# Row degrees from the column matmuls instead of VectorE row sums, in a two-layer graph kernel

### Which function is being tuned?

```python
keep = (u >= 0.1)
x1 = layernorm(x + adj @ (x * keep / 0.9))
deg = clip(sum(adj, axis=1) + 1.0, 1.0, None)
h_neigh = (adj @ x1 + x1) / deg
z = concat([x1, h_neigh], axis=1) @ W + b
o = relu(z)
o = o / max(norm(o), 1e-12)
return layernorm(x1 + o)
```

### What does the change do?

VectorE no longer sums rows. The first feature of x1 is replaced by 1.0 in `feats` (the true value goes to `lead`), so that the first row of the layer 2 product is the degree. The weights of the first feature are subtracted from the other rows of W, which undoes the replacement; the bias takes the place of the first row of the own weights, so the add of the bias goes. That this is exact rests on the features of x1 summing to zero in each row. `w_par` has one more column, and `times_w` gets one more matmul with one moving column behind each of its matmuls, into `DEG`; `turn_back` loses its eight one-column matmuls. `normalise` takes the degree from `DEG`. The operands of the closing part are double buffered, results lie in `agg2` and are stored from there in longer runs, and in the second closing pair `times_w` stands after its first block instead of after all three.

```diff
...
-            for n, (i, j, slot, used, added) in enumerate(loads):
+            for n, (i, j, slot, used) in enumerate(loads):
                 if staged and slot >= SLOTS - STAGE:
                     sp.wait_ge(xd_ready, 2 * CHUNKS)
                     staged = False
                 if used:
                     sp.wait_ge(block_used, used)
-                if added:
-                    sp.wait_ge(summed, added)
...
-                    sp.dma_start(bias[:, :], b.partition_broadcast(P)).then_inc(const_loaded, 16)
+                        sp.dma_start(w_par[agg:agg + D, par, 0:D], w[D:2 * D, :]).then_inc(w_loaded, 16)
+                        sp.dma_start(w_par[own:own + D, par, 0:D], w[D:2 * D, :]).then_inc(w_loaded, 16)
+                        sp.dma_start(w_par[own:own + D, par, D:2 * D], w[0:D, :]).then_inc(w_loaded, 16)
+                    sp.dma_start(w_lead[:, 0, :], w[D, :].partition_broadcast(P)).then_inc(w_loaded, 16)
+                    sp.dma_start(w_lead[:, 1, :], w[0, :].partition_broadcast(P)).then_inc(w_loaded, 16)
+                if n == 8 + NB:
+
+                    sp.wait_ge(w_shifted, 5)
+                    for par in range(2):
+                        own = (1 - par) * D
+                        sp.dma_start(w_par[own:own + 1, par, D:2 * D], b.unsqueeze(0)).then_inc(bias_loaded, 16)
...
+            act.wait_ge(stored, 16 * PAIRS)
...
+            def shift_weights():
+
+                dve.wait_ge(consts_made, 1)
+                for half in range(2):
+                    nc.vector.memset(w_par[half * D:half * D + 1, :, 2 * D:], 1.0).then_inc(w_shifted, 1)
+                dve.wait_ge(w_loaded, 8 * 16)
+                lead2 = w_lead[:, 0, :].unsqueeze(1).to_broadcast([P, 2, D])
+                nc.vector.tensor_tensor(w_par[:, :, 0:D], w_par[:, :, 0:D], lead2, ALU.subtract).then_inc(w_shifted, 1)
+                for par in range(2):
+                    own = slice((1 - par) * D, (2 - par) * D)
+                    nc.vector.tensor_tensor(w_par[own, par, D:2 * D], w_par[own, par, D:2 * D], w_lead[own, 1, :],
+                                            ALU.subtract).then_inc(w_shifted, 1)
...
-                agg = NAT[:, 0:TPB * D].rearrange("p (t d) -> p t d", d=D)
+                agg = NAT.rearrange("p (t d) -> p t d", d=D)
                 dve.wait_ge(nat_done, k + 1)
                 dve.wait_ge(xd_ready, 2 * CHUNKS)
                 if k >= 1:
                     dve.wait_ge(x1_ready, k)
-                then(nc.vector.tensor_tensor(h, agg, feats[:, tiles, D:2 * D], ALU.add))
-                then(nc.vector.tensor_scalar(rdeg[:, tiles], NAT[:, TPB * D:TPB * D + TPB], 1.0, 1.0,
-                                             ALU.add, ALU.max))
-                nc.vector.reciprocal(rdeg[:, tiles], rdeg[:, tiles]).then_inc(nat_read, 1)
+                nc.vector.tensor_tensor(h, agg, feats[:, tiles, D:2 * D], ALU.add).then_inc(nat_read, 1)
+                dve.wait_ge(nat_read, k + 1)
+                then(nc.vector.memset(feats[:, tiles, D:D + 1], 1.0))
                 centre_and_square(h, squares, stat[:, 0, 0:TPB], TPB)
                 nc.vector.tensor_scalar(stat[:, 2, 0:TPB], stat[:, 0, 0:TPB], 1.0 / D, LN_EPS, ALU.mult,
                                         ALU.add).then_inc(ln_var, 1)
                 dve.wait_ge(ln_std, k + 1)
                 then(nc.vector.reciprocal(stat[:, 5, 0:TPB], stat[:, 3, 0:TPB]))
-                nc.vector.tensor_tensor(feats[:, tiles, D:2 * D], h, wide(stat[:, 5, 0:TPB], TPB),
+                then(nc.vector.tensor_tensor(lead[:, tiles], h[:, :, 0], stat[:, 5, 0:TPB], ALU.mult))
+                nc.vector.tensor_tensor(feats[:, tiles, D + 1:2 * D], h[:, :, 1:D],
+                                        stat[:, 5, 0:TPB].unsqueeze(2).to_broadcast([P, TPB, D - 1]),
...
-                        vs = [next(use) for _ in range(len(blocks_of(k, ev)))]
                         add_column(ev[1], ev[2])
-                        if ev[0] == "CU":
-                            add_rows(vs[-1])
-                    else:
-                        add_rows(next(use))
                     if k == 0 and e in XU_AFTER:
                         mask(1 + XU_AFTER.index(e))
-                fold_rows(k)
+                if k == 0:
+                    shift_weights()
...
-                own = feats[:, tiles, D:2 * D]
+                own = feats[:, tiles, D + 1:2 * D]
                 dve.wait_ge(z_done, q + 1)
                 if q >= 1:
                     dve.wait_ge(result_ready, q)
-                then(nc.vector.tensor_tensor(rows_work, z[:, :, 0:D], wide(rdeg[:, tiles], PT), ALU.mult))
+                nc.vector.tensor_scalar(stat[:, 7, :], DEG, 1.0, None, ALU.max).then_inc(deg_read, 1)
+                dve.wait_ge(deg_read, q + 1)
+                then(nc.vector.reciprocal(stat[:, 7, :], stat[:, 7, :]))
+                then(nc.vector.tensor_tensor(rows_work, z[:, :, 0:D], wide(stat[:, 7, :], PT), ALU.mult))
                 nc.vector.tensor_tensor(rows_work, z[:, :, D:2 * D], rows_work, ALU.add).then_inc(z_read, 1)
                 dve.wait_ge(z_read, q + 1)
-                then(nc.vector.tensor_tensor(rows_work, rows_work,
-                                             bias[:, :].unsqueeze(1).to_broadcast([P, PT, D]), ALU.add))
...
-                then(nc.vector.tensor_tensor(rows_work, rows_work, own, ALU.add))
+                then(nc.vector.tensor_tensor(rows_work[:, :, 0], rows_work[:, :, 0], lead[:, tiles], ALU.add))
+                then(nc.vector.tensor_tensor(rows_work[:, :, 1:D], rows_work[:, :, 1:D], own, ALU.add))
...
+            def close_columns(q):
+
+                g, m = grouped[0], order[q]
                 dve.wait_ge(block_used, group_end[g])
                 dve.wait_ge(col_out, grouped_in_steps)
                 dve.wait_ge(low_out, NB - 1)
+                if q >= 2:
+                    dve.wait_ge(z_done, q - 1)
+                nc.vector.tensor_tensor(operands[q % 2][0:D, 0, :], COL[g % 2][0:D, :], agg2[0:D, m, :],
+                                        ALU.add).then_inc(agg_ready, 1)
+                nc.vector.tensor_tensor(operands[q % 2][D:2 * D, 1, :], COL[g % 2][D:2 * D, :],
+                                        agg2[D:2 * D, m, :], ALU.add).then_inc(agg_ready, 1)
+                grouped[0] += 1
...
-                        nc.tensor.matmul(NAT[h * D:(h + 1) * D, c * D:(c + 1) * D], agg1[:, nodes],
-                                         ident_two[:, :], start=True, stop=True)
-                pe.wait_ge(folded, k + 1)
-                for c in range(TPB):
-                    for h in range(2):
-                        nodes = slice(c * P + h * D, c * P + (h + 1) * D)
-                        done = nc.tensor.matmul(NAT[h * D:(h + 1) * D, TPB * D + c:TPB * D + c + 1],
-                                                sums_folded[:, nodes], ones[:, :], start=True, stop=True)
+                        done = nc.tensor.matmul(NAT[h * D:(h + 1) * D, c * D:(c + 1) * D], agg1[:, nodes],
+                                                ident_two[:, :], start=True, stop=True)
                 done.then_inc(nat_done, 1)
...
+                if q >= 1:
+                    pe.wait_ge(deg_read, q)
+                else:
+                    pe.wait_ge(nat_read, NB)
                 for par in range(2):
                     for c in range(TPB):
                         for h in range(2):
                             nodes = slice(c * P + h * D, c * P + (h + 1) * D)
-                            done = nc.tensor.matmul(psum[h * D:(h + 1) * D, 2 * (q % 2) + par, c * P:(c + 1) * P],
-                                                    operands[:, par, nodes],
-                                                    w_par[:, par, :], start=True, stop=True)
+                            nc.tensor.matmul(psum[h * D:(h + 1) * D, 2 * (q % 2) + par, c * P:(c + 1) * P],
+                                                    operands[q % 2][:, par, nodes],
+                                                    w_par[:, par, 0:2 * D], start=True, stop=True)
+                            done = nc.tensor.matmul(DEG[h * D:(h + 1) * D, par * TPB + c:par * TPB + c + 1],
+                                                    operands[q % 2][:, par, nodes],
+                                                    w_par[:, par, 2 * D:], start=True, stop=True)
                 done.then_inc(z_done, 1)
...
-                    if ended < 2 <= ended + len(pair):
+                    due = 1 if q == SHORT else 2
+                    if ended < due <= ended + len(pair):
...
```

More of the change, by code:

```diff
@@ L40 @@
 STAGE = 4
+SHORT = 1
 XU_AFTER = (2, 4, 6)
@@ L115, in plan @@
     last = {b: n for n, b in enumerate(order)}
-    free_at, sums_at, loads_in = [0] * SLOTS, [0] * SLOTS, [0] * SLOTS
-    held, uses, loads, sums, met = {}, [], [], 0, set()
+    free_at, loads_in = [0] * SLOTS, [0] * SLOTS
+    held, uses, loads = {}, [], []
     for group in groups:
@@ L123, in plan @@
```

(80 more changed lines are left out.)

### Where does the old version spend its time?

How to read it: one execution, slowest core, us unless ns; L and a number is a source line. 1 busy time by engine, 2 the same in 40 slices (tenths; PEclk the granted TensorE clock), 3 DMA queues, 4 the chain that set the end, 5 groups by cost and what they waited for, 6 DMA issues and landing times.

```text
span 986.3 us, 11838 instructions
## 1 busy us (share of the span) xinstructions
PE 932.9 (95%) x4992; PEld 336.6 (34%) x4992; DVE 741.1 (75%) x621; ACT 49.6 (5%) x97; POOL 1.8 (0%) x10
## 2 busy tenths in 40 slices
PE   5779899999999999999999999999999999998993
PEld 1122225433333333333333333333333333344441
DVE  4789999999997969596774865837747795818777
ACT  2100000000000000000000000000000000012111
POOL 0000000000000000000000000000000000000000
PEclk9899999999999999999999999999999999999997
DMA  9999999999999899988999989699799877989941
GB/s 364 408 422 420 421 421 412 375 407 386 401 355 406 315 404 372 423 335 336 418 357 414 361 322 418 269 400 401 293 383 422 316 267 285 316 336 362 421 153 28
DMA packets 57669, 353.23 MB, mean 358 GB/s; under 512 B 14352, under 2 KB 14352, under 8 KB 15376
## 3 DMA queue, kind: packets, MB, share of 16 engines
q1 hardware_dynamic: 49296, 350.38, 88.8%
q10 hardware_dynamic: 8320, 2.10, 0.9%
HBM read 350.36 MB, written 2.10 MB: 357 GB/s over the span
## 4 chain that ended last, share of the span: by engine, by line
PE 78%; DMA 10%; DVE 9%; issue 1%; SPq 1%; ACT 0%; DVEq 0%
PE psum L545 51%; PE psum L554 23%; DMA adj_slots<-in_adj 8%; DVE sums L376 4%; DMA adj_slots<-in_u 2%; PE psum L648 1%; SPq L254 1%; PE psum L633 1%; PE psum L602 1%; PE psum L568 1%; PE psum L574 1%; DVE sums L372 0%; SPq L241 0%; DVE sums L383 0%; DVE feats L465 0%
## 5 line engine op out<-in xcount | busy, mean ns | idle before, releaser
L545 PE MATMUL psum<-adj_slots,feats 128*64 128x512 f32 x2048 | 679.1, 601 | 34.0 <-DMA adj_slots<-in_adj 24.0
L376 DVE TENSOR_TENSOR sums<-sums,adj_slots 128x2048 f32<-128x2048 f32 x224 | 513.0, 2290 | 25.9 <-DMA adj_slots<-in_adj 8.1
L602 PE MATMUL psum<-adj_slots,feats 128*64 128x512 f32 x960 | 420.8, 593 | 0.0
L545 PEld LDWEIGHTS psum<-adj_slots,feats 128*64 128x64 f32 x2048 | 214.3, 138 | 459.1 <-issue 383.9
L554 PE MATMUL psum<-adj_slots,feats 128*64 128x512 f32 x1088 | 254.7, 592 | 0.2 <-DVE feats L416 0.2
L554 PEld LDWEIGHTS psum<-adj_slots,feats 128*64 128x64 f32 x1088 | 82.9, 137 | 152.2 <-issue 149.2
L602 PEld LDWEIGHTS psum<-adj_slots,feats 128*64 128x64 f32 x960 | 130.4, 137 | 0.4
L431 DVE TENSOR_TENSOR agg<-psum,agg 128x512 f32<-128x512 f32 (+1 forms) x49 | 33.8, 689 | 121.4 <-PE psum L554 108.7
L372 DVE TENSOR_TENSOR sums<-adj_slots 128x2048 f32<-128x2048 f32 x16 | 36.7, 2293 | 6.7 <-DMA adj_slots<-in_adj 4.9
L299 ACT COPY agg<-psum 128x512 f32<-128x512 f32 x16 | 9.4, 586 | 588.9 <-PE psum L545 462.0
L407 DVE TENSOR_TENSOR sums_folded<-psum,feats 128x256 f32<-128x256 f32 x16 | 6.8, 422 | 39.4 <-PE psum L574 39.4
(11 more groups left out here) (47 smaller groups left out, 174.2 us busy)
## 6 DMA issues: line engine op xcount, KB each, us to landing
adj_slots<-in_adj SPq DMA_DIRECT2D x330, 1024.0 KB, 8.5
adj_slots<-in_x SPq DMA_DIRECT2D x4, 512.0 KB, 14.8
adj_slots<-in_u SPq DMA_DIRECT2D x4, 512.0 KB, 15.5
out<-feats ACTq DMA_DIRECT2D x8, 256.0 KB, 4.7
w_par<-in_w SPq DMA_DIRECT2D x6, 16.0 KB, 17.1
bias<-in_b SPq DMA_DIRECT2D x1, 32.0 KB, 14.0
```

The source lines that it names most:

```text
L376: nc.vector.tensor_tensor(sums[:, :, :], sums[:, :, :], blk, ALU.add).then_inc(summed, 1)
L545: yield nc.tensor.matmul(UP[k % 2][h * D:(h + 1) * D, :], feats[:, v.j * TPB + t, 0:D], blk[:, t, :], start=not seen[h], stop=not todo[h])
L602: done = nc.tensor.matmul(LOW[k % 2], feats[:, v.j * TPB + t, D:2 * D], adj_slots[:, v.slot, t, :], start=not lows, stop=lows == lows_todo ...
```

### How long did it take before?

| | |
|---|---|
| time, median of 3 | 989.32 us (989.18 to 989.48) |
| profiled execution, its own time | 988.07 us |
| its span | 986.3 us |
| TensorE busy | 932.9 us (95%) |
| VectorE busy | 741.1 us (75%) |
| HBM read and written | 350.36 MB, 2.10 MB |
| chain that ended last | PE 78%, DMA 10%, DVE 9% |

### What was expected?

Transfers bound the kernel to about 124 us, VectorE's slot releases to 190, PE from 200 us on. Row sums -4, turns -6, times_w +16, earlier place and stores -2 turn 989.3 into about 993, set to 992 us, range 980 to 997.

### Did it help?

The kernel now needs 0.55% less time.

The changed kernel takes 983.76 us (median of 4 runs, 983.62 to 983.93) against 989.25 us (989.02 to 989.48) before: a ratio of 0.9945, 95% interval 0.9927 to 0.9962. It is faster by 5.5 us; I had forecast a loss of about 3 us. The profiled execution of the changed kernel has a span of 981.9 us, 4.4 less than the one of before; the latter, at 988.07 us, was 1.2 us faster than the median of its kernel, and so the traces show 1.1 us less of a gain than the medians.

The account below looks back on a forecast made before the run.

Parts of the forecast that it names:

- the price of the one-column matmuls in `times_w`: In the closing part: each times_w call grows from 1.75 to about 4 us, plus 16 us over seven calls.
- The row that I had measured such a price on: Second closing pair, one block alone in one half: 23 records take 6.17 us, 8 of them about 0.4 each, twice the price.
- My own second term: In the turns: removing the degree matmuls saves 0.4 us a turn, about 6 us in all.
- My sum of 993 us: Whole kernel: 989.3 - 4 - 6 + 16 - 2, about 993 us, then set to 992.
- Row sums off the critical path: Before about 190 us: taking about 550 us of row sums off VectorE frees little, 4 us allowed.
- The matmuls taken out of the turns: In the turns: PE loses 256 records of degree matmuls, 0.4 us a turn, about 6 us in all.
- The earlier place of the first times_w: In the closing part: together with the longer store runs it gives back about 2 us.
- The strongest way to the other side: In times_w: halves keep overlapping, calls grow under 1 us, about 982 us; faster by over 0.2% was given 0.34.

### Why was the prediction wrong?

**The main cause of the measured outcome.** The one-column matmuls cost no more in their new place than in the old one. With eight of them alone put back into each turn of the steps, where TensorE sets the time, the kernel takes 990.16 us instead of 983.76: taking them out gained 6.4 us. With the new ones of seven calls of `times_w` left out it takes 977.40 us: putting them there cost 6.4 us. The two cancel, and the kernel keeps its other gains. One is the row sums: with them alone put back it takes 987.17 us, 3.4 us more. The other is the reordered closing part: in the traces it is 2.5 us longer although its calls of `times_w` grew by 6.4, so the rest of it became 3.9 us shorter; how much of this is the earlier place of the first `times_w` and how much the buffers and stores was not separated. The costs of single changes do not add up to the 5.5 us measured (6.4 + 3.4 + 7.1 - 6.4 = 10.5, the 7.1 being the earlier place taken back); the kernel with the earlier place taken back has a wait of 4.1 us where the kernel before had 2.7, and a loss of clock of about 3.3 us that the trace of the kernel before does not have. What else makes up the difference was not traced.

**The step that failed** was the price of the one-column matmuls in `times_w`. I argued that a product and the one-column matmul behind it share a half of the output, so that the next half's product has to wait for both, and that a call would grow from 1.75 to about 4 us, 16 us over seven calls. It grew to 2.66 us, 6.4 us over seven calls: this one term is off by 9.6 us. The next half's product does not wait. In the timeline of the changed kernel two products and two one-column matmuls take 0.34 us together; and with all sixteen one-column matmuls written behind the products the kernel took 983.77 us, the products 1.74 us as without them and the one-column matmuls 0.88. So each adds 0.055 us to the call and breaks no overlap. A price of about 4 us is that of products that follow one another in the same half: with the loops turned round, so that four products in a row go to one half, a call took 4.3 us and the kernel 997.02 us. The row that I had measured such a price on, a block all of whose matmuls go to one half, was of this kind and not a stream in which the halves alternate. My own second term had the right price: 0.4 us for the eight one-column matmuls of a turn is 0.05 us each.

My sum of 993 us without that error is 983.4 us, within half a microsecond of the measured time, and that is in part luck. In the traces the transfers' stage gave 3.1 us where I had put 4, the turns 5.1 where I had put 6, the closing part besides its calls 3.9 where I had put 2, and the first 190 us lost 1.3 where I had put nothing.

Why the records of products and one-column matmuls do not start in the order written is open. Each half may work through its own matmuls in the order written, beside the other; their steps fit this, 0.34 us for a product and its one-column matmul in one half alone as in the changed kernel. Or the order was changed, by the build, when it splits an fp32 matmul into its two passes, or by the chip. The Trainium skill, page "TensorE: Matmul & The Clock Gate", section "The mechanism", says that matmuls start and end in program order while weight loads may be pulled ahead. If that holds across the two halves, it was the build; no run here looks between these.

**Row sums off the critical path: right.** I read that VectorE held back slots only while transfers were the limit, and allowed 4 us for about 550 us of row sums; that engine's busy time fell by 576 us. With the sums alone put back the kernel took 987.17 us, 3.4 us more; its trace loses 2.4 us between the turns of steps 3 and 4 and nothing in the following 629 us. Nearly four fifths of an engine's work were worth a third of a per cent, because the chain after 200 us was TensorE's.

**The matmuls taken out of the turns: right.** I estimated 0.4 us a turn and 6 us in all. The trace gives 634.3 - 629.2 = 5.1 us over eleven steps, 0.46 each, and with these matmuls alone put back the kernel took 6.4 us more.

**The earlier place of the first times_w: right in sign, too small in what it protects.** I put 2 us on it and on the longer store runs together. From the turn of step 15 to the fourth `turn_x1` the changed kernel needs 33.2 us, the one before 35.1, although calls in between got longer. With the call alone back in its old place that stretch takes 39.9 us and the kernel 990.87 us: TensorE waits 4.1 us for VectorE instead of 0.7, and after that wait the profiled execution was granted 0.50 of its clock, 1.2 GHz, for some 5 us. The Trainium skill, page "TensorE: Matmul & The Clock Gate", section "HAM oscillation — how this bites in real kernels", describes bursts of matmuls that start at the lower clock after a wait, there for a transfer; this trace agrees, with 0.50 behind the 4.1 us. Four of the eight executions of that kernel took about 991.5 us and the others 988.7 to 990.3, so not every one may have lost the clock. With the grown calls but not the earlier place, the change would have been no gain: 990.87 us against 989.06 for the kernel before.

**The strongest way to the other side was named**: that the halves keep overlapping and a call grows by under 1 us, about 982 us. That is what happened, with 0.9 us and 983.8. I held it less likely than the opposite; the changed time lies inside my range of 980 to 997 us but on the side of it that I had not made my forecast.

**What stays open.** The first 190 us are 1.3 us longer in the changed kernel's trace than in that of the kernel before. About half of this, by an estimate, is a gap in the transfers: between 35 and 40 us they ran at 297 GB/s where the kernel before had 356, 0.3 MB less, which is 0.7 us at 421 GB/s. What made the gap, and the rest of the 1.3 us, no run explains. The runs of the kernel before, with the sums back, with the matmuls back and with the late call scatter over 1 to 3 us. The changed kernel scatters over 0.3 us, but it had four runs only, beside four of the kernel before that scattered over 0.5. Whether the kernel before sometimes gets the lower clock behind its own wait of 2.7 us in the closing part, as the kernel with the late call does, its one trace does not show: it was granted 1.00 from 885 to 905 us.

### What carries over to other kernels?

Take an engine's work off only for what it holds back: where TensorE sets the time, eight one-column matmuls a turn were worth more (6.4 us) than some 550 us of VectorE sums (3.4 us). Price a small matmul put into a stream of overlapping ones by what the same small matmul costs elsewhere in the trace, 0.055 us here, and look in a trace whether neighbours still overlap; that the halves alternate is worth a factor of 1.6 in the call. When a call grows just ahead of a wait between engines, look at how long TensorE then stands idle, since the clock behind the wait can cost as much again (3.3 us behind 3.4 us of added wait here).

### What did the runs show of the hardware that was not expected?

- Matmuls written as product, one-column, product, one-column over alternating halves started as two products and then two one-column matmuls, 0.34 us for the four; in one half only, one product and its one-column matmul took as long, 0.33 us.
- A one-column fp32 matmul with 64 weight columns takes 0.055 us of TensorE in a stream of its kind (sixteen in 0.88 us), half as much as a product with 128 moving columns in an alternating stream (sixteen in 1.74 us).
- One wait of 4.1 us of TensorE was followed by a granted clock of 0.50 between 890 and 895 us and 0.86 in the next 5 us; one of 0.7 us in the same place was followed by 1.00, and so was one of 2.7 us in the kernel before.
- VectorE busy for 455 of 630 us on SBUF and VectorE busy for 64 of 629 us left 629 us of TensorE-bound work equally long (629.3 and 629.2 us).
